# A state-space mixer with a routed expert layer: the first chunk's convolution on VectorE, the B and C product one state later, half of du on VectorE

### What is the reference?

```python
xz = layernorm(x) @ W_in                       # 4096 tokens, two sequences of 2048
x, z = split(xz)
x = silu(causal_conv(x, 4 taps, per channel) + conv_b)      # u in the kernel
dt_in, B, C = split(x @ W_x)
dt = softplus(dt_in @ W_dt + b_dt)
h_t = exp(dt_t * A) * h_(t-1) + (dt_t * x_t) * B_t          # 512 channels, 16 states; du = dt * x
y = sum over states of h_t * C_t + x_t
x = inputs + (y * silu(z)) @ W_out
out = x + routed_expert_layer(layernorm(x))    # 16 experts
```

### What was edited?

In the first chunk each projected block is scaled by its last tap from PSUM into u by ScalarE, VectorE adds the other three taps, and ScalarE applies silu; the diagonal products of this chunk are gone. The evacuations of its z2, z3 and of the second chunk's xnT move into the first chunk's step 0, and the second chunk's normalisation moves up behind dti0. In the lists the product of B and C (bc) moves from step 9 to step 10, ct follows, and the dt, z and router products shift. VectorE makes the second half of each later chunk's du, in step 15 behind its second scan, in the place of GpSimd.

```diff
         MID = [["uT0", "uT1"], [], ["yT0", "yT1"], ["cv0"],
                ["cv1"], ["cv2"], ["out1"], ["cv3"],
-               [], ["dti1"], ["dt0"], ["dt2"],
-               ["z0"], ["xhT0", "xhT1"], ["rt0"], ["xnT0", "xnT1"]]
+               [], ["dti1"], ["dt0"], ["dt1"],
+               ["dt3"], ["xhT0", "xhT1"], ["z2"], ["rt1", "xnT0", "xnT1"]]
         END = [["xi0"], ["xi1", "xi2", "xi3"], ["yT2", "yT3"], [],
                ["out0"], [], ["out2"], ["out3"],
-               ["dti0"], ["bc"], ["ct", "dt1"], ["dt3"],
-               ["z1"], ["z2"], ["z3", "rt1"], []]
+               ["dti0"], [], ["bc"], ["ct", "dt2"],
+               ["z0"], ["z1"], ["rt0", "z3"], []]
         EVAC_A = [[], ["uT1", "xi0"], ["xi2", "xi3"], ["yT2", "yT3"],
                   ["cv0"], ["cv1", "out0"], ["cv2"], ["out2"],
-                  ["out3"], ["dti0"], ["bc"], ["ct", "dt1"],
-                  ["dt3"], ["z0", "z1"], ["z2"], ["z3", "rt1"]]
+                  ["out3"], ["dti0"], [], ["bc"],
+                  ["ct", "dt2"], ["z0"], ["z1"], ["rt0", "z3"]]
+        EVAC_M = [["rt1"] if s == 15 else [] for s in range(NS)]
         EVAC_B = [["uT0"], ["xi1"], ["yT0", "yT1"], [],
                   [], [], ["out1"], ["cv3"],
-                  [], ["dti1"], ["dt0"], ["dt2"],
-                  [], ["xhT0", "xhT1"], ["rt0"], ["xnT0", "xnT1"]]
-        FIRST = ["xi0", "xi1", "cv0", "xi2", "cv1", "xi3", "cv2", "cv3", "dti0", "dti1", "bc", "dt0", "dt1", "dt2",
+                  [], ["dti1"], ["dt0"], ["dt1"],
+                  ["dt3"], ["xhT0", "xhT1"], ["z2"], ["xnT0", "xnT1"]]
+        FIRST = ["xi0", "xi1", "xi2", "xi3", "dti0", "dti1", "bc", "dt0", "dt1", "dt2",
                  "dt3", "ct", "z0", "z1", "z2", "z3", "xnT0", "xnT1"]
...
-                            if pre and s == 13:
+                            if pre and s == 14:
...
-                            if units and pre and s in (14, 15):
-
-                                k = s - 14
-                                half = slice(2 * k, 2 * k + 2)
-                                pool.wait_ge(dt_ready, a * 2 + (k + 1))
+                            if units and pre and s == 14:
+
+                                half = slice(0, 2)
+                                pool.wait_ge(dt_ready, a * 2 + 1)
                                 pool.tensor_tensor(du[nxt][:, half], dt[nxt][:, half], u[:, half],
                                                    ALU.mult).then_inc(du_ready, 1)
...
+                            if post and s == 13:
+                                normalise_mid(q, p, (2, 3))
                             for name in wanted(EVAC_A[s], q):
                                 evacuate(q, name)
+                            if q == 0 and s == 0:
+                                evacuate(-1, "z2")
+                                evacuate(-1, "z3")
...
+                            for name in wanted(EVAC_M[s], q):
+                                evacuate(q, name)
+                            if q == 0 and s == 0:
+                                evacuate(-1, "xnT0")
...
+                            if q == 0 and s == 0:
+                                evacuate(-1, "xnT1")
...
-                        for name in ("xi0", "xi1", "cv0", "xi2", "cv1", "xi3", "cv2"):
-                            evacuate(q, name)
-                        keep_tail(q, 0, 0)
-                        evacuate(q, "cv3")
+                        for k in range(IB):
+                            begin_conv(q, k)
+                            if k > 0:
+                                sigmoid_of(q, k - 1)
+                        sigmoid_of(q, IB - 1)
                         act.preload_act_table_set(LOG_SET)
                         guess(norm_in, 1, nt_in, guess_in)
-                        for name in ("dti0", "dti1", "bc", "dt0", "dt1"):
+                        evacuate(q, "dti0")
+                        normalise_in(1, range(TT))
+                        for name in ("dti1", "bc", "dt0", "dt1"):
                             evacuate(q, name)
                         softplus_exp(q, 0, 0)
                         evacuate(q, "dt2")
@@ -599,9 +614,21 @@
                         softplus_log(0, 1)
                         for name in ("ct", "z0", "z1"):
                             evacuate(q, name)
-                        normalise_in(1, range(TT))
-                        for name in ("z2", "z3", "xnT0", "xnT1"):
-                            evacuate(q, name)
+
+                    def begin_conv(q, k):
+
+                        mm_wait(act, q, f"xi{k}")
+                        bank, _ = mm_bank(q, f"xi{k}")
+                        act.activation(u[:, k, :], bank[:], ACT.Identity,
+                                       scale=vecs[:, (TAPS - 1) * IB + k:(TAPS - 1) * IB + k + 1],
+                                       bias=vecs[:, CONVB + k:CONVB + k + 1]).then_inc(conv_begun, 1)
+                        act.activation(spill[0][:, k, :], bank[:, TC - SPILL:], ACT.Copy
+                                       ).then_inc(tail_kept if k == IB - 1 else conv_begun, 1)
+
+                    def sigmoid_of(q, k):
+
+                        evacuated(act, q, f"xi{k}")
+                        act.activation(u[:, k, :], u[:, k, :], ACT.Silu).then_inc(first_u, 1)
...
+                        def first_taps(q, k):
+
+                            if k < IB - 1:
+                                dve.wait_ge(conv_begun, 2 * k + 2)
+                            else:
+                                dve.wait_ge(conv_begun, 2 * k + 1)
+                                dve.wait_ge(tail_kept, 1)
+                            bank, free = mm_bank(q, f"xi{k}")
+                            for j in range(SPILL):
+                                late = SPILL - j
+                                if j > 0:
+                                    dve.wait_ge(taps_added, k * (SPILL - 1) + j)
+                                done = dve.scalar_tensor_tensor(out=u[:, k, late:], in0=bank[:, 0:TC - late],
+                                                                scalar=vecs[:, j * IB + k:j * IB + k + 1],
+                                                                in1=u[:, k, late:], op0=ALU.mult, op1=ALU.add)
+                                done.then_inc(free if j == SPILL - 1 else taps_added, 1)
...
+                            for k in range(IB):
+                                first_taps(q, k)
...
+                                if units and pre and s == 15 and i == 1:
+                                    dve.wait_ge(dt_ready, a * 2 + 2)
+                                    dve.tensor_tensor(du[nxt][:, 2:4], dt[nxt][:, 2:4], u[:, 2:4], ALU.mult
+                                                      ).then_inc(du_ready, 1)
```

More of the change, by code:

```diff
@@ L116, in mixer_moe @@
         diag_ready = sem("diag_ready")
+        conv_begun = sem("conv_begun")
+        taps_added = sem("taps_added")
+        first_u = sem("first_u")
         halo_loaded = sem("halo_loaded")
@@ L191, in mixer_moe @@
         BANK = dict(uT0=0, uT1=1, xi0=0, xi1=1, xi2=0, xi3=1, yT0=0, yT1=1, yT2=0, yT3=1, cv0=0, cv1=1, out0=0, cv2=1,
-                    out1=0, out2=1, cv3=0, out3=1, dti0=0, dti1=1, bc=0, dt0=1, ct=0, dt1=1, dt2=0, dt3=1, z0=0, z1=1,
-                    xhT0=0, xhT1=1, z2=0, rt0=1, z3=0, rt1=1, xnT0=0, xnT1=1)
+                    out1=0, out2=1, cv3=0, out3=1, dti0=0, dti1=1, dt0=0, bc=1, dt1=0, ct=1, dt2=0, dt3=1, z0=0,
+                    xhT0=1, xhT1=0, z1=1, z2=0, rt0=1, z3=0, rt1=1, xnT0=0, xnT1=1)
@@ L194, in mixer_moe @@
         BANK_FIRST = {name: k % 2 for k, name in enumerate(FIRST)}
         ORDER = [name for s in range(NS) for name in MID[s] + END[s]]
-        assert ORDER == [name for s in range(NS) for name in EVAC_A[s] + EVAC_B[s]]
+        assert ORDER == [name for s in range(NS) for name in EVAC_A[s] + EVAC_M[s] + EVAC_B[s]]
         def kind_of(name):
@@ L573, in chunk @@
                                 softplus_exp(q, a, 1)
-                            if post and s == 12:
-                                normalise_mid(q, p, (2, 3))
                             if ahead and s == 13:
@@ L616, in keep_tail @@
                         evacuated(act, q, "xi3")
-                        act.wait_ge(halo_loaded, a + 1)
+                        act.wait_ge(halo_loaded, a)
                         act.activation(spill[nxt][:], conv[:, :, TC:], ACT.Copy).then_inc(tail_kept, 1)
@@ L687, in evacuate @@
                         bank, free = mm_bank(q, name)
[L688 to L691, removed]
                         if kind == "dt":
@@ L817, in product @@
                             ready(f"xi{k}")
-                            pe.wait_ge(halo_loaded, a + 1)
-                            if q < 0:
+                            pe.wait_ge(halo_loaded, a)
+                            if q == 0:
                                 pe.wait_ge(diag_ready, TAPS * IB)
@@ L822, in product @@
                             if q < 0:
```

(7 more changed lines are left out.)

### What did one profiled run look like?

The page is one execution under the profiler, slowest core; times in us unless marked ns, Lnnn a source line. Parts: engine busy times, 40 slices in busy tenths (PEclk is TensorE's granted clock), DMA queues, the critical chain, the costliest instruction groups (busy, mean ns, idle before and its releaser), DMA issues. The chain is left out here.

```text
span 1288.2 us, 16351 instructions
## 1 busy us (share of the span) xinstructions
PE 1031.5 (80%) x5449; PEld 692.3 (54%) x5449; DVE 1112.8 (86%) x1458; ACT 794.1 (62%) x1419; POOL 1019.4 (79%) x551
## 2 busy tenths in 40 slices
PE   5987869887987988898798879875666415999996
PEld 2344446545644554564456446445554213799995
DVE  2079899999999999998999999899996388799994
ACT  3466766686577668557866866685553200688884
POOL 1099799999989999998999999899992100678884
PEclk9999999998999999899989999996857657999998
DMA  3112112222122222212222222221130330577763
GB/s 120 52 49 66 59 55 77 78 84 67 63 79 83 71 86 82 69 62 69 82 78 78 69 66 62 80 83 50 63 101 2 152 143 6 176 241 246 247 182 34
DMA packets 72903, 116.34 MB, mean 90 GB/s; under 512 B 11722, under 2 KB 50292, under 8 KB 68596
## 3 DMA queue, kind: packets, MB, share of 16 engines
q1 hardware_dynamic: 65396, 106.38, 25.3%
q0 software_dynamic: 7168, 8.66, 3.6%
q10 hardware_dynamic: 256, 0.26, 0.1%
HBM read 101.64 MB, written 13.37 MB: 89 GB/s over the span
## 5 line engine op out<-in xcount | busy, mean ns | idle before, releaser
L925 DVE TENSOR_TENSOR_SCAN h<-dx,carry,h 128x512 f32<-128x512 f32 x512 | 635.1, 1270 | 25.3 <-POOL h L460 14.4
L460 POOL TENSOR_TENSOR h<-du,bb 128x2048 f32<-128x2048 f32 x128 | 581.5, 4544 | 22.7 <-DVE du L958 21.6
L659 ACT ACTIVATE dx<-dt,a_sb 128x512 f32<-128x512 f32 x512 | 351.1, 691 | 253.5 <-DVE h L925 249.4
L762 PE MATMUL hT<-ident,h 128*128 128x128 f32 x1344 | 217.9, 297 | 126.5 <-DVE h L925 95.2
L762 PEld LDWEIGHTS hT<-ident,h 128*128 128x128 f32 x1344 | 163.0, 151 | 229.0 <-DVE h L925 158.7
L897 DVE SCALAR_TENSOR_TENSOR y<-hT,c_tok,y 128x512 f32<-128x512 f32 x312 | 226.6, 728 | 18.0 <-PE hT L762 17.7
L470 POOL TENSOR_TENSOR h<-h,cc 128x512 f32<-128x512 f32 (+1 forms) x128 | 216.7, 1693 | 28.1 <-ACT carry L653 28.1
L864 PE MATMUL mm<-conv,tap_diag 128*128 128x512 f32 x256 | 116.7, 599 | 0.6 <-ACT u L710 0.2
L1445 POOL DMA_INDIRECT xe<-xhat_dram,idx_all x32 | 41.8, 1305 | 83.8 <-POOLq L1131 69.4
L780 PE MATMUL acc<-ident,h 128*128 128x128 f32 x704 | 105.8, 287 | 1.7 <-POOL h L470 1.6
L864 PE MATMUL mm<-u,w_x_sb 128*128 128x512 f32 (+1 forms) x192 | 92.9, 630 | 8.1 <-ACT u L543 7.3
(11 more groups left out here) (209 smaller groups left out, 1611.6 us busy)
## 6 DMA issues: line engine op xcount, KB each, us to landing
bb<-b_scratch SPq DMA_DIRECT2D x128, 256.0 KB, 3.4
raw<-in_L_ffn_fc_weight_dram SPq DMA_DIRECT2D x32, 1024.0 KB, 5.5
cc<-b_scratch SPq DMA_DIRECT2D x128, 128.0 KB, 2.9
x_in<-in_L_attn_inputs_dram SPq DMA_DIRECT2D x8, 512.0 KB, 4.6
x_res<-in_L_attn_inputs_dram SPq DMA_DIRECT2D x8, 512.0 KB, 4.7
out_dram<-x_res SPq DMA_DIRECT2D x8, 512.0 KB, 4.0
xhat_dram<-xhat SPq DMA_DIRECT2D x8, 512.0 KB, 3.2
b_all<-in_L_ffn_fc_bias_dram SPq DMA_DIRECT2D x1, 2048.0 KB, 20.3
```

The lines of the kernel that those rows point to most:

```text
L460: pool.tensor_tensor(h[ring(q, s)][:], du[par][:], bb[s % NBB][:].unsqueeze(1).broadcast_to([P, IB, TC]), ALU.mult).then_inc(db_ready, 1)
L659: act.activation(dx[i % 2][:], dt[par][:, i, :], ACT.Exp, scale=a_sb[:, i, s:s + 1]).then_inc(da_ready, 1)
L762: last = pe.transpose(hT[(n - 1) % 2][:, i * P:(i + 1) * P], h[ring(q, s)][:, i, t * P:(t + 1) * P], ident[:])
L925: dve.tensor_tensor_scan(h[ring(q, s)][:, i, :], dx[i % 2][:], h[ring(q, s)][:, i, :], carry[:, par, s, i:i + 1], ALU.mult, ALU.add).then_ ...
```

### How long did it take before?

| what | before |
|---|---|
| median of 3 runs (lowest to highest) | 1290.72 us (1289.26 to 1290.92) |
| profiled execution, its span | 1289.93 us, 1288.2 us |
| mean granted TensorE clock | 0.914 |
| VectorE, GpSimd, TensorE, ScalarE busy | 1112.8, 1019.4, 1031.5, 794.1 us |
| scans (L925), x512, VectorE | 635.1 us, 1270 ns each; idle before them 25.3, of it 14.4 for GpSimd's h |
| h<-du,bb (L460), x128, GpSimd | 581.5 us, 4544 ns each; idle before them 22.7, of it 21.6 for the first du |
| y additions (L897), x312, VectorE | 226.6 us, 728 ns each |
| first scan starts | 72.27 us |

### What did the forecast say?

VectorE was taken to set the pace inside chunks, with GpSimd the later one at boundaries. Minus 7.5 (start), plus 8.5 (boundaries), minus 1 (moved products) made no change: 1290.5 us, range 1284 to 1297.

### What happened to the run time?

Change in run time: -0.95%.

The changed kernel takes 1278.82 us (median of 4 runs, 1277.95 to 1279.37) against 1290.82 us before: a ratio of 0.9905, 95% interval 0.9888 to 0.9922, so it is 12.0 us faster. The profiled execution took 1279.37 us, its span is 1277.3 us, the mean granted TensorE clock 0.905. The last scan ends at 970.55 us in place of 981.34, and what follows it takes 306.8 us in both kernels, so the gain lies ahead of it.

The account below looks back on a forecast made before the run.

Parts of the forecast that it names:

- the moved products: Around states 10 to 12 of a chunk: moved dt and B/C products ease ScalarE and TensorE, 1 us allowed.
- half of du on VectorE: At seven chunk boundaries: state 0's product waits for VectorE, 1.2 to 1.4 us longer each, about 8.5 us lost.
- the first chunk: At the start: VectorE multiply-adds finish u near 33 us; first B-times-du product moves by about 7.5 us.
- the end of that hold: Before the first scan: late evacuations end ScalarE's hold, worth little, since GpSimd's product then holds the scan.
- faster: Whole kernel: a faster result needs boundaries that hide the du half; chance 0.34.

### Why was the prediction wrong?

The prediction said no change, 1290.5 us in a range of 1284 to 1297; the kernel went from 1290.8 to 1278.8 us, below the range. The main cause of the gain is one product moved by one step: bc, TensorE's product that makes the next chunk's B and C. With bc alone put back into step 9 of a chunk's 16 steps (one for each state), the changed kernel took 1300.4 us in place of 1278.8; with the moved products alone, the kernel before went from 1290.2 us, its median beside those runs, to 1274.2. Added one after the other, the parts gave minus 16.1 for the moved products (to 1274.2), plus 12.5 for the half of du on VectorE (to 1286.7) and minus 7.9 for the first chunk (to 1278.8). These are successive differences and so must add up; what supports them is that the half of du cost 12.5 us with the old first chunk and with the new one. The move of bc alone on the kernel before was not run. The other moved products seem to gain nothing without it: 1300.4 is 5.6 us above the 1294.8 that the first chunk and the half of du alone would leave of the kernel before, an estimate that adds the parts (1290.2 - 7.9 + 12.5).

**The failed step: the moved products.** "The moved dt and B/C products ease ScalarE and TensorE around states 10 to 12; I allow 1 us." They are worth 16. The prediction looked at GpSimd's lateness at the chunk's boundary and left the largest of VectorE's waits inside the chunks unread. In the page of the kernel before they stand behind the y additions, the last two figures of the row:

```profile
L897 DVE SCALAR_TENSOR_TENSOR y<-hT,c_tok,y 128x512 f32<-128x512 f32 x312 | 226.6, 728 | 18.0 <-PE hT L762 17.7
```

VectorE's y additions waited 17.7 us, in 12 waits, for hT, the h of a state that TensorE has turned. The bc product, 3.6 us long, was issued at the end of step 9, close behind dti1, a product for the next chunk's dt that took 3.6 to 5.3 us. TensorE executed in its listed order, so the turns of state 9 started only when bc had ended, and VectorE waited 1.8 us in a chunk with a quick dti1 and up to 3.2 us with a slow one. With bc one step later the waits for hT fell from 18.2 us to 3.4 in all, and to 1.4 with the moved products alone. The Trainium skill's page "TensorE: Matmul & The Clock Gate" (section "Step-by-step: what each phase is for") says that matmuls keep their program order; the trace agrees, for in one chunk bc ran until 372.2 ahead of turns whose input was ready at 369.3.

**The mis-sized term: half of du on VectorE.** The forecast was 1.2 to 1.4 us for each of seven boundaries between chunks, 8.5 us in all; the mechanism was right. The next chunk's first product of B and du can't start before VectorE's half ends, so GpSimd idles 4.05 us there although it is relieved of 2.4. VectorE spends 1.13 us on the half and then waits 1.68 for GpSimd in place of 1.25, together 1.6 us at a boundary. From the first chunk's first scan to the eighth's, which spans the seven boundaries, the profiled executions became 9.5 us longer with the new first chunk and 9.8 with the old one. The medians say 12.5 both times (1266.4 to 1278.8, 1274.2 to 1286.7). With the new first chunk the profiled spans differ by 12.1 us: beside the 9.5, 0.5 lies ahead of the first scan, 0.9 in the last chunk and 1.2 behind the last scan, stretches in which nothing was moved; why they differ is not shown. With the old one the spans differ by 10.0. So the boundaries account for about 10 us, and the rest of the 12.5 is not shown to come from them.

**The term that came out near its size: the first chunk.** Forecast was a last u (the convolution's output) near 33 us and 7.5 us won; u was ready at 32.80, after twelve multiply-adds from 22.26 to 32.1, and putting the old first chunk back cost 7.9 us. That the sum came so close is in part luck, for two sizes on the way missed in opposite directions. TensorE stood idle for 4.02 us ahead of the next product (dti0, the first for dt's input), which had a granted clock of 0.56 on average (32.8 to 39.6), for the most part the lower level of 1.2 GHz, where it had 1.00 before (41.7 to 45.2). It took 6.7 us until its evacuation (32.85 to 39.55) in place of 3.7; that gave back 3 us, not the 1 to 2 allowed for, so that the first product of B and du moved by 5.9 us, not 7.5. Before, the first scan had waited for ScalarE's decay (dx) 1 us beyond GpSimd's product; the end of that hold, called worth little, brought this 1 us more: the first scan came 7.0 us sooner.

**The order of the terms.** The change's three parts were put on one scale, and the one that looked like bookkeeping got the smallest number without a row behind it; it outweighed each of the others. The prediction also made "faster" depend on boundaries that hide the half of du. They did not hide it, and the kernel got faster all the same.

### What carries over to other kernels?

When a change reorders work on an engine that looks idle enough, read who waits for that engine on the one that sets the pace, and look for two long jobs issued between two short ones that the pacing engine needs; in the kernel with the moved products alone, where such a pair is spread over two steps, 1.4 of 18.2 us of these waits were left. Before you move work from a late engine to the one that sets the pace, ask whether the pacing engine would have waited anyhow, and whether the late engine will then wait for the moved work. Here GpSimd had to wait 4.05 us for it: with the half of du left on GpSimd this kernel took 1266.4 us, 12.5 less than with the change as made. When a change has several parts, find a row of the profile for each one before adding them up.

### What did the runs show of the hardware?

The same product of TensorE, dti1, took 3.60 us in three of the seven chunks in which it runs and 4.21 to 5.30 in the other four, in one execution. Stretches around a quick and a slow one in the kernel before (start:end, its length, busy us of PE, PEld, DVE, ACT, POOL, then the granted TensorE clock, DMA share, GB/s):

```profile
364.00:368.60 4.60, 4.60 (x20) 2.51 (x18) 4.60 (x6) 2.59 (x6) 4.18 (x4) 1.00 0.25 84
592.30:598.50 6.20, 6.20 (x20) 2.94 (x18) 5.46 (x7) 2.50 (x5) 5.93 (x4) 0.72 0.27 68
```

A granted clock of 0.72 on average means that part of the second stretch ran at 1.2 GHz and the rest at 2.4 GHz. In the chunk at 477 us TensorE had idled 2.60 us ahead of the same turns, as in the chunk at 591, and still had the full clock (1.00 from 477 to 481), so the idle time just before doesn't tell the two apart in these runs.

A multiplication of 128x1024 float32 values took GpSimd 2.35 to 2.41 us and VectorE 1.22. The Trainium skill's page "GPSIMD Engine Reference" (section "Elementwise — side-by-side cycle accounting") has a table in which GpSimd's float32 tensor_tensor addition is about twice as slow as VectorE's; the trace agrees for the multiplication, with a factor of 1.9 to 2.0. Here the slower engine was the cheaper place: with this half of du on GpSimd the kernel took 1266.4 us, with it on VectorE 1278.8.
